# Sorting for a mixture of experts: one-hots of eight columns per VectorE operation, and the search of the two best logits in the routing stage

### Which function is being tuned?

```python
def _L1_ffn_ref(x, gate_w, W, atoms, expert_atom_weights, importance, mask_idx):
    TOP_K = 2
    B, S, H = x.shape                       # 16, 384, 512
    xt = x.reshape(-1, H)
    logits = jnp.clip(xt @ gate_w.T, -50.0, 50.0)
    top_w, top_idx = jax.lax.top_k(logits, TOP_K)
    rw = jax.nn.softmax(top_w, axis=-1)
    deltas = jax.nn.softmax(expert_atom_weights, axis=-1) @ atoms
    weighted = deltas * jax.nn.sigmoid(importance)
    rows = mask_idx // H
    cols = mask_idx % H
    vals = jnp.einsum('tk,tks->ts', rw, weighted[top_idx])
    xg = xt[:, cols]
    contrib = jax.ops.segment_sum((xg * vals).T, rows, num_segments=H)
    out = xt @ W.T + contrib.T
    return out.reshape(B, S, H)
...
h = h + _L1_ffn_ref(_layernorm(h, axis=-1), ...)
```

### What was edited?

The search (MAX8 and the search of its indices) moves from the sort stage into the steps of the routing stage, one tile three and four steps behind the tile's normalisation; the routing loop of VectorE becomes straight code. In the sort stage the one-hots are built for eight columns at a time, with three tensor-by-tensor operations instead of 24 tensor-by-scalar ones: the tile comparison (8 x 55), the place comparison (8 x 128), and, behind a drain, the product of the tile one-hots with the token numbers and gates (8 x 2 x 55). The ring is two groups of eight columns. The count of matmuls stays.

```diff
-def route_rows(nc, mem, h_in, xn_out, logits, w):
+def route_rows(nc, mem, h_in, xn_out, logits, top, tix, w):
...
+                one = lambda v, d: v[:, bass.ds(s.t(d), 1), :].rearrange("p a e -> p (a e)")
+                if s.live(-3):
+                    dve.wait_ge(logits_ready, s.t(-2))
+                    dve.max(one(top, -3), one(logits, -3)).then_inc(top_ready, 1)
+                if s.live(-4):
+                    dve.wait_ge(top_ready, s.t(-3))
+                    dve.max_index(one(tix, -4), one(top, -4), one(logits, -4))
             stats(s0, 0)
             stats(s0, 1)
-            run_tiles(dve, 0, TILES + 2, U, step, peel=4, drop=3)
+            for t in range(TILES + 4):
+                step(Step(0, t, U, True))
...
-def sort_tokens(nc, mem, logits, gate_of, source, expert, w, deltas):
+def sort_tokens(nc, mem, top, tix, gate_of, source, expert, w, deltas):
...
+    G = 8
     with ExitStack() as ctx:
         sb = lambda name, shape, dt=F32: ctx.enter_context(nc.sbuf_tensor("srt_" + name, shape, dt))
-        top, tix = sb("top", [P, TILES, 8]), sb("top_index", [P, TILES, 8], U32)
         tf = sb("top_index_f", [P, 2, TILES])
         io8, iop, ioe = sb("expert_numbers", [P, NE]), sb("place_numbers", [P, P]), sb("tile_numbers", [P, ETILES])
         ids = sb("token_ids", [P, COLS])
         before, beforeb, onesb = sb("before", [P, P]), sb("before_bf16", [P, P], BF16), sb("ones_bf16", [P, P], BF16)
         ones = sb("ones", [P, COLS])
-        gates = sb("gates", [P, COLS])
+        marks = sb("ids_and_gates", [P, COLS, 2])
+        gates = marks[:, :, 1]
...
-        ohp, oht = sb("place_one_hot", [P, 4, P]), sb("tile_one_hot", [P, 4, 2, STILES])
+        ohp, oht = sb("place_one_hot", [P, 2, G, P]), sb("marked_one_hot", [P, 2, G, 2, STILES])
+        hot = sb("tile_one_hot", [P, 2, G, STILES])
...
-            def step(s):
-                j = s.c // TILES
-                pe.wait_ge(hot_ready, s.t(1))
-                first, last_ = s.static and s.c % TILES == 0, s.static and s.c % TILES == TILES - 1
-                pe.matmul(psS[j][:, :, :].rearrange("p a t -> p (a t)"), ohp[:, s.slot(), :],
-                          oht[:, s.slot(), :, :].rearrange("p a t -> p (a t)"),
-                          start=first, stop=last_, skip_group_check=True).then_inc(hot_used, 1)
-            run_halves(pe, 0, COLS, U, step, TILES)
+            for c in range(COLS):
+                j, g = c // TILES, c // G
+                if c % G == 0:
+                    pe.wait_ge(hot_ready, g + 1)
+                last = pe.matmul(psS[j][:, :, :].rearrange("p a t -> p (a t)"), ohp[:, g % 2, c % G, :],
+                                 oht[:, g % 2, c % G, :, :].rearrange("p a t -> p (a t)"),
+                                 start=c % TILES == 0, stop=c % TILES == TILES - 1, skip_group_check=True)
+                if c % G == G - 1:
+                    last.then_inc(hot_used, 1)
...
+            dve.tensor_copy(marks[:, :, 0], ids[:, :])
             dve.memset(ones[:, :], 1.0)
-            for t in range(TILES):
-                dve.max(top[:, t, :], logits[:, t, :])
-            dve.drain()
-            for t in range(TILES):
-                dve.max_index(tix[:, t, :], top[:, t, :], logits[:, t, :])
...
-            def step(s):
-                sl, j = s.slot(), s.c // TILES
-                if s.live(-4):
-                    dve.wait_ge(hot_used, s.t(-3))
-                col = lambda v: v[:, bass.ds(s.t(), 1)]
-                ts(ohp[:, sl, :], iop[:, :], col(pf[:, 1, :]), None, ALU.is_equal)
-                ts(oht[:, sl, 0, :], ioe[:, own(j)], col(pf[:, 2, :]), col(ids), ALU.is_equal, ALU.mult)
-                ts(oht[:, sl, 1, :], ioe[:, own(j)], col(pf[:, 2, :]), col(gates), ALU.is_equal, ALU.mult)\
+            for g in range(COLS // G):
+                c, j, sl = slice(G * g, G * g + G), G * g // TILES, g % 2
+                if g >= 2:
+                    dve.wait_ge(hot_used, g - 1)
+                tt(hot[:, sl], spread(ioe[:, own(j)], 1, G), pf[:, 2, c].unsqueeze(2).broadcast_to([P, G, STILES]), ALU.is_equal)
+                tt(ohp[:, sl], spread(iop[:, :], 1, G), pf[:, 1, c].unsqueeze(2).broadcast_to([P, G, P]), ALU.is_equal)
+                dve.drain()
+                tt(oht[:, sl], spread(hot[:, sl], 2, 2), marks[:, c, :].unsqueeze(3).broadcast_to([P, G, 2, STILES]), ALU.mult)\
                     .then_inc(hot_ready, 1)
-            run_halves(dve, 0, COLS, U, step, TILES)
-            dve.wait_ge(hot_used, COLS)
+            dve.wait_ge(hot_used, COLS // G)
...
```

More of the change, by code:

```diff
@@ L2168, in route_rows @@
         h_loaded, stored = [[sem(f"{n}{i}") for i in range(4)] for n in ("h_loaded", "stored")]
-        consts, cst, var_ready, rstd_ready, xn_ready, xT_in_psum, xT_copied, logits_in_psum, logits_ready = [
+        consts, cst, var_ready, rstd_ready, xn_ready, xT_in_psum, xT_copied, logits_in_psum, logits_ready, top_ready = [
             sem(n) for n in ("consts", "const_set", "var_ready", "rstd_ready", "xn_ready", "xnT_in_psum",
-                             "xnT_copied", "logits_in_psum", "logits_ready")]
+                             "xnT_copied", "logits_in_psum", "logits_ready", "top_ready")]
         rows = lambda ap: ap.rearrange("(t p) n -> p t n", p=P)
@@ L2305, in sort_tokens @@
         weights = ExpertWeights(nc, mem, ctx, w, *deltas)
-        U = 4
         block = ctx.enter_context(nc.Block())
@@ L2593, in moe_all @@
         logits, gate_of = keep("router_logits", [P, TILES, NE]), keep("gates_of_places", [P, ETILES])
+        top, tix = keep("top", [P, TILES, 8]), keep("top_index", [P, TILES, 8], U32)
         source = keep("tokens_of_places", [P, 2, ETILES], I32)
@@ L2597, in moe_all @@
         stage(lambda sems: delta_values(nc, sems, a, delta_map, merged, scatter_to))
-        stage(lambda sems: route_rows(nc, sems, first_rows[:, 0:D], [first_rows[:, D:], second_rows[:, 0:D]], logits, a))
-        stage(lambda sems: sort_tokens(nc, sems, logits, gate_of, source, expert, a,
+        stage(lambda sems: route_rows(nc, sems, first_rows[:, 0:D], [first_rows[:, D:], second_rows[:, 0:D]], logits,
+                                      top, tix, a))
+        stage(lambda sems: sort_tokens(nc, sems, top, tix, gate_of, source, expert, a,
                                        (delta_map, merged, scatter_to, wall)))
```

### What did one profiled run look like?

One profiled execution on the slowest core, in us unless ns is written; L12 is line 12 of the kernel. 1 busy time (PEld: TensorE's weight loads), 2 busy tenths in 40 slices (PEclk: granted clock), 3 DMA queues, 4 the chain that ended last, 5 costly groups with the idle time before them and its releaser, 6 DMA issues. The chain is left out here.

```text
span 3999.3 us, 67593 instructions
## 1 busy us (share of the span) xinstructions
PE 3168.4 (79%) x22809; PEld 1877.6 (47%) x22928; DVE 2424.4 (61%) x4946; ACT 1300.5 (33%) x2386; POOL 1633.8 (41%) x1613
## 2 busy tenths in 40 slices
PE   0445999899999918888888479999999465489898
PEld 0344555555555503333333246666665465344444
DVE  9554665555556578888888556666665745922122
ACT  0101443443444334455455433333332611011111
POOL 5896444444444304444444111111111012645555
PEclk6555998999999959999999789999999555589999
DMA  1001000000000030010010111111100365245454
GB/s 59 0 0 32 18 25 20 23 23 20 23 23 25 17 154 27 32 37 31 32 37 32 60 63 60 53 49 49 49 33 33 120 216 177 85 148 185 157 183 158
DMA packets 125839, 256.56 MB, mean 64 GB/s; under 512 B 21915, under 2 KB 42027, under 8 KB 122479
## 3 DMA queue, kind: packets, MB, share of 16 engines
q1 hardware_dynamic: 99960, 170.44, 12.4%
q0 software_dynamic: 25664, 82.99, 6.4%
HBM read 147.86 MB, written 100.27 MB: 62 GB/s over the span
## 5 line engine op out<-in xcount | busy, mean ns | idle before, releaser
L1085 POOL TENSOR_TENSOR ffn_val<-ffn_val,ffn_gate 128x512 f32<-128x512 f32 x192 | 252.9, 1326 | 402.3 <-DVE ffn_val L1205 402.1
L2579 PE MATMUL exp_ps<-expert_weights,exp_xT 128*128 x880 | 406.9, 606 | 8.6 <-issue 6.0
L2551 DVE SCALAR_TENSOR_TENSOR exp_result<-exp_ps,gates_of_places,exp_row_pair 128x512 f32<-128x512 f32 x110 | 82.6, 751 | 377.3 <-PE exp_ps L2579 377.3
L481 POOL TENSOR_TENSOR ssd_dA_steps<-ssd_dA,ssd_causal 128x2048 f32<-128x2048 f32 x48 | 187.8, 3912 | 260.4 <-DVE ssd_dA L619 260.4
L262 PE MATMUL tok_ps<-tok_Wa,tok_V 128*128 128x64 f32 x512 | 117.0, 423 | 214.3 <-POOL tok_Wa L243 207.0
L808 PEld LDWEIGHTS ssd_ps<-ssd_x_dt,ssd_mixing_matrix 64*64 64x64 f32 x6144 | 206.2, 137 | 165.8 <-issue 165.8
L1740 PE MATMUL att_ps<-att_x_parts,att_qkv_ternary 128*128 128x384 bf16 x1536 | 271.8, 328 | 2.8 <-DVE att_x_parts L1602 2.5
L2579 PEld LDWEIGHTS exp_ps<-expert_weights,exp_xT 128*128 128x128 f32 x880 | 159.6, 191 | 185.5 <-issue 183.3
L1251 PE MATMUL ffn_ps<-ffn_val_ternary,ffn_x_int_T 128*128 128x512 bf16 x756 | 200.2, 384 | 49.0 <-DVE ffn_val L1205 42.1
L2529 ACT ACTIVATE exp_xT<-exp_ps 128x512 f32<-128x512 f32 x110 | 65.7, 597 | 528.9 <-PE exp_ps L2567 528.9
L808 PE MATMUL ssd_ps<-ssd_x_dt,ssd_mixing_matrix 64*64 64x16 f32 x6144 | 234.1, 210 | 0.0
(11 more groups left out here) (392 smaller groups left out, 6992.5 us busy)
## 6 DMA issues: line engine op xcount, KB each, us to landing
h<-ssd_result SPq DMA_DIRECT2D x48, 256.0 KB, 2.1
ffn_h<-h SPq DMA_DIRECT2D x48, 256.0 KB, 2.7
h<-ffn_result SPq DMA_DIRECT2D x48, 256.0 KB, 2.0
att_h<-h SPq DMA_DIRECT2D x16, 768.0 KB, 6.5
att_h_again<-h SPq DMA_DIRECT2D x16, 768.0 KB, 5.4
first_rows<-att_result SPq DMA_DIRECT2D x48, 256.0 KB, 2.1
rt_h<-first_rows SPq DMA_DIRECT2D x48, 256.0 KB, 3.9
first_rows<-rt_xn SPq DMA_DIRECT2D x48, 256.0 KB, 2.0
```

The source lines that it names most:

```text
L481: pool.tensor_tensor(R[:, :, :], dA[:, p, :].unsqueeze(2).broadcast_to([P, HEADS, CH]), spread(u01[:, :], 1, HEADS), ALU.mult).then_inc(R_ ...
L1085: pool.tensor_tensor(vp[:, p, c], vp[:, p, c], gp[:, c], ALU.mult).then_inc(product_ready, 1)
L2579: last = pe.matmul(Y[s.slot()][:, :], xT[:, s.slot(0, 2), k, :], wall[:, k, bass.ds(e, 1), :].rearrange("p a n -> p (a n)"), start=(k == 0 ...
```

### How fast was the old version?

| what | value |
| --- | --- |
| time, median of 3 | 3999.83 us (3982.23 to 4001.6) |
| the profiled execution: its own time, its span | 4001.03 us, 3999.3 us |
| busy, share of the span: TensorE, VectorE, ScalarE, GpSimd | 79%, 61%, 33%, 41% |
| 3250 to 3300 us (routing): VectorE, GpSimd busy; granted TensorE clock; DMA share | 24.61 us, 8.73 us; 0.50; 0.67 |
| 3400 to 3450 us (sorting): VectorE, GpSimd busy; granted TensorE clock; DMA share | 48.88 us, 37.03 us; 0.50; 0.34 |
| 3450 to 3500 us (sorting): VectorE, GpSimd busy; granted TensorE clock; DMA share | 50.00 us, 23.95 us; 0.50; 0.11 |

### What happened to the run time?

New time over old: 0.992, so faster.

The changed kernel took 3966.26 us (median of 20 executions, 3949.89 to 3991.6) against 3999.63 us of the kernel before, measured beside it on the same chip: the ratio is 0.992, with a 95% interval of 0.9904 to 0.9935. Faster was forecast, by 39 us; the gain is 33 us, and the time lies inside the forecast's range. The profiled execution took 3972.36 us, with a span of 3970.6 us.

The account below looks back on a forecast made before the run. The prediction took the sort stage to end with GpSimd's adds instead of VectorE's one-hots: 40 us off the 3999.8 us before, 2 us allowed for the search in routing, giving 3961 us, range 3944 to 3977.

Parts of the forecast that it names:

- The stage will end with GpSimd, and only some 40 us of VectorE's gain reach the end: Sort stage: VectorE and TensorE finish ahead of GpSimd's adds, ending at 3474; 3513.7 - 3474 = 40 us gained, rest slack.
- The adds may move a few us either way: Sort stage: GpSimd a few us later if longer VectorE operations hold its scatters, earlier if adds meet less interference.
- A group costs at most 3.4 us, and VectorE is through near 3441: Sort stage one-hots: 2,344 elements a group at 1.44 ns each; twelve groups 41 us, VectorE through near 3441 instead of 3511.
- TensorE needs 0.32 us a matmul and would end near 3465: Sort stage: from 41 matmuls in 13.25 us, 192 take 62 us and end near 3465, ahead of GpSimd.
- The searches mostly fall into routing's waits; 2 us allowed: Routing stage: the moved search, some 10 us, mostly falls into VectorE's 54.0 us wait, nearly all for the rows' load.
- The way to the other side, 41 us on GpSimd and 24 us on routing: Grouped operations and GpSimd exclude each other; searches add 0.5 us to each of 48 routing tiles: 4025 us; slower 0.02.

### Why was the prediction right, and where its sum was off?

The main cause, outright: the sort stage was ended by VectorE's one-hots and is now ended by GpSimd's adds to the expert weights. VectorE finished its part 61 us earlier within the profile (3513.7 to 3452.5 us), the stage became 30.8 us shorter (138.95 to 108.18 us), and the rest of VectorE's gain is slack behind GpSimd. That the adds set the end is shown by leaving half of them out: the stage fell by another 23.4 us, to 84.7 us. That the grouping is what took VectorE off the end is shown by moving the search alone: VectorE stayed last, and the stage took 128.7 us. With the grouping alone GpSimd was last, by 11.6 us, and the stage took 116.3 us. As to the number, 3961 us forecast and 3966.26 measured, some luck helped: the sort stage gave 9 us less than forecast, and routing, for which 2 us were added, gave 3 us back, so that two errors of opposite sign left 5 us.

- *The stage will end with GpSimd, and only some 40 us of VectorE's gain reach the end.* Right in kind: GpSimd's adds were last by 29 us. The term was mis-sized, 40 us forecast and 30.8 measured, in three pieces. First, the adds took 52.06 us instead of the 47.09 taken over from the profile before (+5.0). Secondly, the step from the last work to the next stage took 1.33 us behind VectorE and 3.98 us behind GpSimd (+2.7); the forecast subtracted one engine's end from the other's as if the barrier cost the same behind both. Thirdly, the 32 scatters took 43.0 us instead of 41.8 (+1.2), and the stage began with them in both kernels; that the longer VectorE operations might hold the scatters was foreseen and put at nothing. The scatters took 42.4 to 43.1 us in all four kernels with grouped one-hots and 41.4 and 41.8 us in the two without. These make 8.9 of the 9.2 us; most of the rest is rounding, as the subtraction gives 39.7 and not 40.
- *The adds may move a few us either way.* It was left open, and the runs settle it. With the last two groups left out, so that the grouped operations end as the adds begin, the adds took 47.68 us; with two groups beside them 52.06; with six groups beside them, as the search put back into the sort stage has it, 60.5 us. Against 47.09 us that is 2.5 us for each of two groups and 2.2 us for each of six, of the 2.8 us that a group takes on VectorE by itself. The old tensor-by-scalar operations cost the adds nothing (47.09 and 47.23 us), though a place one-hot itself went from 0.28 to 1.59 us. The Trainium skill, page "SBUF — State Buffer", section "Who interferes with whom", says that VectorE and GpSimd share a pair of ports under an exclusive lock. This case agrees on the tensor-by-tensor operations, of whose time 2.2 to 2.5 of 2.8 us a group is added to the adds; on the short tensor-by-scalar ones the loss here is VectorE's alone.
- *A group costs at most 3.4 us, and VectorE is through near 3441.* The bound held where GpSimd did not add: 2.81 us a group. The two groups beside the adds took 6.6 us each, and the one-hots ended at 3443.7. It cost nothing, being slack.
- *TensorE needs 0.32 us a matmul and would end near 3465.* Wrong, without consequence. The 0.32 us was read as TensorE's own rate, but it was the pace at which VectorE delivered: three one-hots in 0.65 us for every column, which takes two matmuls. Given eight columns at once, their 16 matmuls took 3.75 us at the same granted clock of 0.50, 0.23 us each, and 2.04 us, 0.13 each, at the 1.00 that the clock reached in the changed kernel. There TensorE was done within 4 us of the last group, near 3447.5.
- *The searches mostly fall into routing's waits; 2 us allowed.* Right in that routing pays nothing for them: it took 168.9 us instead of 172.0, and 169.1 with the search moved alone. With the old routing stage put back, and the one-hots grouped, it took 171.5. Wrong in where they fall: VectorE was busy for 89.5 us of the stage instead of 80.4, and the wait for the rows, which was to hold the search, gave up only 2.2 us (54.0 to 51.8). VectorE's wait for the gate product gave up 5.6 us (29.1 to 23.5), and the 4.6 us of idle time ahead of the normalisation went away. The same edit also turned VectorE's loop into straight code; which of the two made the 3 us was not tried.
- *The way to the other side, 41 us on GpSimd and 24 us on routing.* The grouped operations do hold the adds up, by 2.2 to 2.5 us a group, but only two of twelve groups met them, because the search had left the stage and the one-hots started 10 us earlier. Neither did the searches lengthen routing.

The two halves of the change don't simply stand side by side: the search alone shortened the sort stage by 10.3 us, the grouping alone by 22.6 us, both by 30.8 us. Under VectorE's end the search is worth its own length; under GpSimd's end it is worth 8.2 us, because it keeps four groups of one-hots off the adds (52.06 us of adds instead of 60.5).

The whole sum by stages, from one profiled execution of each kernel: sort stage -30.8, routing -3.1, last stage +0.5, together -33.4 us; the medians went from 3999.63 to 3966.26 us.

### What carries over to other kernels?

When an operation is sped up on the engine that ends a stage, look up when the next strand ends, and take that end as it will be, not as it was: it may be lengthened by what the faster engine now does beside it, and the handing over may cost more behind another engine. Work that is moved out of a stage can be worth its time even where its engine has slack there, through the collisions that it keeps apart. Where executions differ by tens of us ahead of the change, measure the stage from its first to its last operation, and not the whole.

### What did the runs show of the hardware?

The clock of TensorE was not expected to move. Stretches of the kernel before and of the one after, with the busy time and count of each engine, the granted clock, the DMA share and GB/s:

```profile
3474.00:3513.00 39.00, 38.11 (x120) 30.08 (x120) 38.06 (x182) 0.00 (x0) 0.00 (x0) 0.50 0.00 0
```

```profile
3401.00:3412.00 11.00, 6.68 (x42) 6.50 (x43) 9.71 (x12) 0.00 (x0) 8.56 (x9) 0.69 0.03 3
3412.00:3430.00 18.00, 13.12 (x105) 11.89 (x103) 17.48 (x20) 0.00 (x0) 7.08 (x8) 1.00 0.42 158
3430.00:3448.00 18.00, 9.54 (x48) 8.84 (x48) 14.01 (x11) 0.00 (x0) 18.00 (x10) 0.64 0.24 89
```

```profile
3427.73 2.04 PE L2348 MATMUL srt_psS<-srt_marked_one_hot,srt_place_one_hot 128*128 128x110 f32 x16 [0.78 <-DVE srt_marked_one_hot L2440]
...
3437.15 3.75 PE L2348 MATMUL srt_psS<-srt_marked_one_hot,srt_place_one_hot 128*128 128x110 f32 x16 [4.57 <-DVE srt_marked_one_hot L2440]
```

The first fence is of the kernel before, the second of the one after; the third is from the timeline after, one group's matmuls at either level of the clock. The columns ahead of the clock are TensorE, its weight loads, VectorE, ScalarE and GpSimd. Fed column by column, TensorE counted as busy for 38.11 of 39 us and stayed at 0.50 of its full clock, the lower level (1.2 GHz). Fed eight columns at a time, with waits between, it was granted 0.69 on the mean and then the full 2.4 GHz, and fell back when the groups came 6.6 us apart. The stretch with the larger busy share was thus the one at the lower level, and busy was not at the best rate: before, 120 matmuls filled 38.11 us, 0.32 us each, while 16 fed at once took 3.75 us, 0.23 each, at the same 0.50. Here the faster clock met no need: with the search put back into the sort stage the clock was 0.50 from 3440 us on, and TensorE was still done 16 us ahead of GpSimd's adds (3476.7 against 3493.4).

The step from the last add of GpSimd to the next stage was 3.93 to 3.98 us in all four kernels where GpSimd ended the stage, and 1.32 to 1.33 us in both where VectorE did. What fills it was not tried.

VectorE's last operations in the changed kernel run while GpSimd adds, and they split by where they read. The four that read PSUM (55 elements) took 0.20 to 0.22 us each; the three behind them that read SBUF (110, 55 and 220 elements) took 1.35 to 1.48 us each, and the last of these, the cast, took 0.27 us in the kernel before, where no add ran beside it.

```profile
3447.54 0.22 DVE L2444 TENSOR_SCALAR srt_token_f<-srt_psS 128x55 f32<-128x55 f32 x1 [3.85 <-PE srt_psS L2348]
...
3448.19 1.35 DVE L2447 TENSOR_SCALAR srt_token_f<-srt_token_f 128x110 f32<-128x110 f32 x1
```
